# Row maxima of a vision layer in tiles of 512 and 288 columns, and a bank for the turned shifts in the ring

## What was changed

The maxima of a row of 3136 keys are taken in five tiles of 512 and two of 288 columns instead of seven of 448. The order of the tiles is given by a table for each chunk of queries (28 tiles, seven turns of four) in which the two heads of a pair alternate. In a step, the third and fourth tile now come after all eight score products instead of between and behind them. The turned shifts get a place of their own in the ring, behind the first four tiles of the next maxima, so each group uses 701 places. In the last block of queries, four tiles go with each of the 25 steps, from the first one, and the turn comes at the second step. VectorE reduces the first four tiles ahead of its copy of the turned rows.

```diff
-    assert MAXES % SB == 1 and STEPS % PB == 1 and GROUPS == SB == PB
-    first_bank = [(g - 1) % SB for g in range(GROUPS)]
+    TURN = PER_STEP
+    assert (MAXES + 1) % SB == 2 and STEPS % PB == 1 and GROUPS == SB == PB
+    first_bank = [2 * ((g - 1) % GROUPS) % SB for g in range(GROUPS)]
+    WIDE, NARROW = 512, 288
+    assert 5 * WIDE + 2 * NARROW == TOKENS
+    ROUND = GROUP * TILES
+    turns = [[(0, NARROW), (1, WIDE), (0, WIDE), (1, WIDE)], [(1, NARROW), (0, WIDE), (1, WIDE), (0, WIDE)]] * 3
+    turns.append([(0, NARROW), (1, NARROW), (0, WIDE), (1, WIDE)])
+    of_round, reached = [], {(r, e): (0, 0) for r in range(PAIRS) for e in range(2)}
+    for e, width in sum(turns, []):
+        r = 0 if reached[0, e][0] < TILES else 1
+        m, at = reached[r, e]
+        of_round.append((r, m, e, at, width))
+        reached[r, e] = m + 1, at + width
+    assert all(v == (TILES, TOKENS) for v in reached.values())
...
-        turn_ps = s_ps[0:GROUP * CHUNKS, 0, 0:CHUNK].bitcast(BF16)
...
-            j, e = divmod(t, 2)
-            j, m = divmod(j, TILES)
-            return (*divmod(j, PAIRS), m, e)
+            return (t // ROUND, *of_round[t % ROUND])
+        def place(t):
+            return t if t < TURN else t + 1
+        def bank(g, i):
+            return (first_bank[g] + i) % SB
+        def turn_ps(g):
+            return s_ps[0:GROUP * CHUNKS, bank(g, TURN), 0:CHUNK].bitcast(BF16)
...
-            def score_max(g, base, t):
-                k, r, m, e = of_tile(t)
+            def wait_bank(q, i):
+                o = i - SB
+                if o < 0:
+                    pe.wait_ge(s_read, q * MAXES + (i + 1))
+                elif o == TURN:
+                    pe.wait_ge(rows_done, q + 1)
+                else:
+                    pe.wait_ge(s_read, q * MAXES + ((o if o < TURN else o - 1) + 1 + SB))
+            def score_max(g, q, t):
+                k, r, m, e, first, width = of_tile(t)
                 at = slice(e * HALF_ROWS, e * HALF_ROWS + MAX_ROWS)
-                pe.wait_ge(s_read, base + (t + 1))
-                nc.tensor.matmul(s_ps[:, (first_bank[g] + t) % SB, 0:TILE], A[g][at, r, 0, k * CHUNK:(k + 1) * CHUNK],
-                                 B[g][at, r, 0, m * TILE:(m + 1) * TILE], start=True, stop=True).then_inc(s_full, 1)
+                wait_bank(q, place(t))
+                nc.tensor.matmul(s_ps[:, bank(g, place(t)), 0:width], A[g][at, r, 0, k * CHUNK:(k + 1) * CHUNK],
+                                 B[g][at, r, 0, first:first + width], start=True, stop=True).then_inc(s_full, 1)
...
-            def turn(n):
-                pe.wait_ge(lo_done, n + 1)
+            def turn(g, q, alone):
+                pe.wait_ge(lo_done, q + 1)
+                if not alone:
+                    wait_bank(q, TURN)
                 for s in range(2):
-                    mm = nc.tensor.transpose(turn_ps[:, s * CHUNK:(s + 1) * CHUNK], shift[:, s, :], ident[:])
+                    mm = nc.tensor.transpose(turn_ps(g)[:, s * CHUNK:(s + 1) * CHUNK], shift[:, s, :], ident[:])
                 mm.then_inc(turned, 1)
             def first():
                 pe.sem_inc(pv_done, PB)
+                for t in range(TURN):
+                    score_max(1, 0, t)
                 pe.wait_ge(ident_cast, 1)
                 pe.wait_ge(cleared, 1 + GROUPS + 2)
-                turn(0)
-                pe.wait_ge(rows_done, 1)
-                for t in range(LEAD):
+                turn(1, 0, False)
+                for t in range(TURN, LEAD):
                     score_max(1, 0, t)
             def body(b, g, n, left):
...
                         step = it * CHUNKS + k
                         last = it == TILES - 1
                         if not last:
-                            mg, base = ng, n * MAXES
+                            mg, q = ng, n
                             tiles = range(LEAD + PER_STEP * step, LEAD + PER_STEP * (step + 1)) if left else range(0)
                         else:
-                            mg, base = nng, (n + 1) * MAXES
-                            tiles = range(LEAD * (k - 2) // (CHUNKS - 2), LEAD * (k - 1) // (CHUNKS - 2)) if left == 2 and k >= 2 else range(0)
+                            mg, q = nng, n + 1
+                            tiles = range(PER_STEP * k, PER_STEP * (k + 1)) if left == 2 else range(0)
                         ready = n * (PAIRS * STEPS) + (PAIRS * step + 1)
-                        if last and left == 2 and k == 2:
+                        if last and left == 2 and k == 0:
                             pe.wait_ge(qk_in[nng], (after(b, g) + int(nng == 2)) * QK_LOADS)
                             if nng == 2:
                                 pe.wait_ge(bias_in, BIAS_LOADS)
-                            pe.wait_ge(rows_done, n + 2)
+                        if last and left and k == TURN // PER_STEP:
+                            turn(nng, n + 1, left == 1)
                         for t in tiles[0:2]:
-                            score_max(mg, base, t)
-                        pe.wait_ge(p_done, ready)
-                        for s in range(SETS):
-                            for e in range(2):
-                                mm = score(g, it, k, 0, e, s)
-                        mm.then_inc(st_full, 1)
-                        if last and left and k == 1:
-                            turn(n + 1)
-                        for t in tiles[2:3]:
-                            score_max(mg, base, t)
-                        pe.wait_ge(p_done, ready + 1)
-                        for s in range(SETS):
-                            for e in (1, 0):
-                                mm = score(g, it, k, 1, e, s)
-                        mm.then_inc(st_full, 1)
-                        for t in tiles[3:]:
-                            score_max(mg, base, t)
+                            score_max(mg, q, t)
+                        sides = (1, 0) if len(tiles) and of_round[tiles[0] % ROUND][2] else (0, 1)
+                        for r in range(PAIRS):
+                            pe.wait_ge(p_done, ready + r)
+                            for s in range(SETS):
+                                for e in sides:
+                                    mm = score(g, it, k, r, e, s)
+                            mm.then_inc(st_full, 1)
+                        for t in tiles[2:]:
+                            score_max(mg, q, t)
                         if before is not None:
                             values(g, n, *before)
...
-            def tiles(g, n, ts):
+            def tiles(g, q, ts):
                 if ts[0] == 0:
-                    dve.wait_ge(max_done, n + 1)
+                    dve.wait_ge(max_done, q + 1)
                 for t in ts:
-                    k, r, m, e = of_tile(t)
-                    dve.wait_ge(s_full, n * MAXES + (t + 1))
-                    nc.vector.reduce_max(tile_max[:, e, r, k, m:m + 1], s_ps[:, (first_bank[g] + t) % SB, 0:TILE], axis=AX.X).then_inc(s_read, 1)
+                    k, r, m, e, first, width = of_tile(t)
+                    dve.wait_ge(s_full, q * MAXES + (t + 1))
+                    nc.vector.reduce_max(tile_max[:, e, r, k, m:m + 1], s_ps[:, bank(g, place(t)), 0:width], axis=AX.X).then_inc(s_read, 1)
                 if ts[-1] == MAXES - 1:
-                    dve.wait_ge(s_read, n * MAXES + (MAXES + SB))
+                    dve.wait_ge(s_read, q * MAXES + (MAXES + SB))
                     nc.vector.reduce_max(row_max[:].rearrange("p e r c -> p (e r c)"), tile_max[:].rearrange("p e r c m -> p (e r c) m"),
                                          axis=AX.X).then_inc(max_done, 1)
...
                 nc.vector.tensor_copy(shift[:, 0, :], neg[:]).then_inc(hi_done, 1)
                 dve.wait_ge(hi_done, n + 1)
                 nc.vector.tensor_tensor(shift[:, 1, :], neg[:], shift[:, 0, :], ALU.subtract).then_inc(lo_done, 1)
+            def turned_rows(g, n):
                 dve.wait_ge(turned, n + 1)
                 at_least(dve, shift_in, n * 128)
-                nc.vector.tensor_copy(shift_rows[:].rearrange("r s t -> r (s t)"), turn_ps[:, :]).then_inc(rows_done, 1)
+                nc.vector.tensor_copy(shift_rows[:].rearrange("r s t -> r (s t)"), turn_ps(g)[:, :]).then_inc(rows_done, 1)
             def first():
                 shifts(0, 0)
-                tiles(1, 0, range(LEAD))
+                tiles(1, 0, range(TURN))
+                turned_rows(1, 0)
+                tiles(1, 0, range(TURN, LEAD))
             def body(b, g, n, left):
                 ng, nng = (g + 1) % GROUPS, (g + 2) % GROUPS
                 if left:
                     tiles(ng, n, range(LEAD, MAXES))
                     shifts(ng, n + 1)
+                    if left == 2:
+                        tiles(nng, n + 1, range(TURN))
+                    turned_rows(nng, n + 1)
                 if left == 2:
-                    tiles(nng, n + 1, range(LEAD))
+                    tiles(nng, n + 1, range(TURN, LEAD))
```

## The program it belongs to

```python
h = tok(x, W, b)                                        # (4, 3136, 192)
q, k, v = heads(layernorm(h))                           # 12 heads of 16
scores = einsum('bhid,bhjd->bhij', q, k) / sqrt(16) + chebyshev_bias
probs = softmax(scores, axis=-1)
ctx = einsum('bhij,bhjd->bhid', probs, v)
h = h + ctx
h = h + ffn(layernorm(h))
```

## The kernel as it stood

| | before |
|---|---|
| time, median of 3 runs | 6011.49 us |
| profiled execution, its own time | 6003.04 us |
| its span | 6001.3 us |
| PE busy | 5741.0 us (96%) |
| VectorE (DVE) busy | 5197.2 us (87%) |
| ScalarE (ACT) busy | 4037.2 us (67%) |
| granted TensorE clock, mean | 0.921 of full speed |

### Profiler output for the unedited kernel

How to read it: one execution, slowest core, us unless ns; L and a number is a source line. 1 busy time by engine, 2 the same in 40 slices (tenths; PEclk the granted TensorE clock), 3 DMA queues, 4 the chain that set the end, 5 groups by cost and what they waited for, 6 DMA issues and landing times. The chain is left out here.

```text
span 6001.3 us, 130719 instructions
## 1 busy us (share of the span) xinstructions
PE 5741.0 (96%) x44912; PEld 2060.3 (34%) x44912; DVE 5197.2 (87%) x9694; ACT 4037.2 (67%) x4877; POOL 194.9 (3%) x151
## 2 busy tenths in 40 slices
PE   7899999999999999999999999999999999999666
PEld 5333323333333333333333333333333333211344
DVE  4677789999999999999999999999999999700488
ACT  3111117777777777777777777777777777899367
POOL 2000100000000000000000000000000000000221
PEclk8555559999999999999999999999999999999878
DMA  6532140020030020300301203003012000000511
GB/s 166 118 83 64 64 77 11 6 45 5 7 43 6 18 32 6 45 5 7 43 6 19 31 6 44 5 7 43 6 21 28 6 6 4 6 6 6 179 53 41
DMA packets 193553, 205.97 MB, mean 34 GB/s; under 512 B 57250, under 2 KB 171365, under 8 KB 192869
## 3 DMA queue, kind: packets, MB, share of 16 engines
q1 hardware_dynamic: 189352, 188.15, 15.1%
q10 hardware_dynamic: 3584, 9.64, 0.5%
HBM read 117.87 MB, written 79.23 MB: 33 GB/s over the span
## 5 line engine op out<-in xcount | busy, mean ns | idle before, releaser
L820 ACT ACTIVATE P<-st_ps 128x896 f32<-128x896 f32 x4200 | 3624.0, 915 | 1088.4 <-PE st_ps L724 1082.9
L846 DVE TENSOR_REDUCE tile_max<-s_ps 128x1 f32<-128x448 f32 x7700 | 4266.1, 618 | 88.6 <-PE s_ps L719 34.9
L724 PE MATMUL st_ps<-A,B 64*128 64x448 bf16 x16800 | 2322.3, 350 | 18.2 <-issue 3.1
L719 PE MATMUL s_ps<-B,A 63*128 63x448 bf16 x7700 | 2103.0, 360 | 24.1 <-DVE tile_max L846 16.9
L733 PE MATMUL o_ps<-P,V 128*17 128x448 f32 x16800 | 1986.0, 545 | 0.9 <-ACT P L820 0.9
L719 PEld LDWEIGHTS s_ps<-B,A 63*128 63x128 bf16 x7700 | 546.9, 93 | 2097.3 <-DVE tile_max L846 1856.5
L724 PEld LDWEIGHTS st_ps<-A,B 64*128 64x128 bf16 x16800 | 937.3, 95 | 631.4 <-ACT P L820 251.1
L471 DVE TENSOR_REDUCE tile_max<-s_ps 128x1 f32<-128x448 f32 x700 | 404.2, 619 | 192.8 <-PE s_ps L339 190.4
L733 PEld LDWEIGHTS o_ps<-P,V 128*17 128x17 f32 x16800 | 279.0, 95 | 463.5 <-issue 433.3
L1072 DVE RECIPROCAL rec<-c_ps 112x48 f32<-112x48 f32 x28 | 12.4, 442 | 399.9 <-PE c_ps L1015 396.7
L533 ACT CAST parts<-qk_ps 128x448 bf16<-128x448 f32 x84 | 44.7, 532 | 333.7 <-PE qk_ps L362 333.7
(11 more groups left out here) (122 smaller groups left out, 1709.2 us busy)
## 6 DMA issues: line engine op xcount, KB each, us to landing
qk_scratch<-parts SPq DMA_DIRECT2D x84, 336.0 KB, 2.2
A<-qk_scratch SPq DMA_DIRECT2D x288, 98.0 KB, 6.5
B<-qk_scratch SPq DMA_DIRECT2D x288, 98.0 KB, 7.4
ctx_scratch<-ctx_sb SPq DMA_DIRECT2D x84, 224.0 KB, 2.0
cx<-ctx_scratch SPq DMA_DIRECT2D x28, 672.0 KB, 5.4
v_scratch<-v_sb SPq DMA_DIRECT2D x28, 357.0 KB, 4.1
V<-v_scratch SPq DMA_DIRECT2D x12, 816.0 KB, 13.6
pe_sb<-in_pe SPq DMA_DIRECT2D x28, 336.0 KB, 4.7
```

What stands on the lines that cost most here:

```text
L719: nc.tensor.matmul(s_ps[:, (first_bank[g] + t) % SB, 0:TILE], A[g][at, r, 0, k * CHUNK:(k + 1) * CHUNK], B[g][at, r, 0, m * TILE:(m + 1) * ...
L724: return nc.tensor.matmul(st_ps[:, r, e, 0:TILE], B[g][at, r, s, k * CHUNK:(k + 1) * CHUNK], A[g][at, r, s, it * TILE:(it + 1) * TILE], st ...
L820: nc.scalar.activation(P[:, (g + step) % PB, r, :, :], st_ps[:, r, :, 0:TILE], ACT.Exp).then_inc(p_done, 1)
L846: nc.vector.reduce_max(tile_max[:, e, r, k, m:m + 1], s_ps[:, (first_bank[g] + t) % SB, 0:TILE], axis=AX.X).then_inc(s_read, 1)
```

## Timing with the edit

Run time went down by 2.7%.

With the change the kernel takes 5849.45 us (median of 4 runs, 5835.33 to 5852.43); the kernel before took 6012.17 us beside it. The ratio is 0.9725, with a 95% interval of 0.9708 to 0.9742: 163 us less, where the prediction had 20 us.

What follows compares the result with a forecast made beforehand. The prediction took VectorE's reductions to bound the attention, their work unchanged, and counted only idle time removed at changes of group: 11 x 1.81 is 20 us. Taking most of that gave 5992 us, range 5972 to 6014.

Steps and rivals of the forecast that it cites:

- that VectorE sets the pace, with a reduction every 562 ns: During the attention, VectorE's reductions of 448 columns follow every 562 ns (224.22 us for 399) and bound it; ScalarE has slack.
- the 34.9 us: Waits for tiles over the attention, 34.9 us over 27; 14 us counted as removed at group changes, the rest left standing.
- Its other sign, 1856.5 us: TensorE's weight loads in front of the score tiles wait 1856.5 us for the banks of maxima, read as VectorE setting the pace.
- The new widths remove no VectorE work: In a round, 28 reductions and the same columns remain, so the sum of VectorE's reduction times stays.
- The term for the changes of group: At ten changes of group and the attention's start, VectorE's waits of 0.54 and 1.27 us go: 11 x 1.81 is 20 us.
- The way to slower that it named: Eight score products in a row and less ring work with two 288 tiles: 36 us lost, 6027 us; slower has chance 0.15.
- the 0.13 us that the prediction priced: In the turn with two tiles of 288, 0.13 us of 0.4 us less cover becomes a wait in each of 275 rounds.

## Looking back

### Why the prediction was wrong

**The main cause, which the prediction missed.** A step takes four tiles: products of TensorE, each reduced to row maxima by VectorE, in a ring of three PSUM banks. In the kernel before, each step was a circle through two engines: first tile on TensorE, its reduction on VectorE, the fourth tile (same bank, since the ring has three), the products with the values, and then the first tile of the next step. At the median that is 396 + 625 + 58 + 290 + 879 = 2248 ns, and none of the five parts has slack: in 1622 of 1628 steps the fourth tile starts within 60 ns of the reduction that frees its bank. The change makes the first tile of each four narrow: its reduction takes 448 ns in place of 625, the fourth tile no longer waits (it starts 142 ns after the release of its bank at the median, and within 60 ns in 8 of 1628 steps), and the step falls to 2159 ns, a round of 28 tiles from 15.73 to 15.13 us. Without slack the new circle would be some 330 + 457 + 57 + 308 + 879 = 2031 ns, shorter than the step, so it no longer binds. That is an estimate; its first two parts are those of the run with the old order of products, where the narrow reduction does wait for its tile.

The runs show it. With the ring place for the turned shifts and the old order of products in both, the kernel took 5994.7 us with seven tiles of 448 and 5841.04 us with the new widths: 154 us by the widths alone. With seven tiles of 448 put back, and all the rest of the change kept, it took 5997.29 us, 148 us more than with the change. With the same widths, but the narrow tile last of its four, it took 6052.99 us, 204 us more than the change, and its step of 2275 ns is the same circle, 424 + 692 + 57 + 223 + 879 ns, again without slack.

**The step that failed: that VectorE sets the pace, with a reduction every 562 ns.** The 562 ns were a mean over 399 reductions. Read one by one, the starts lie 541, 530, 531 and 645 ns apart at the median, so a mean of 562 hid a wait of 115 ns for the first tile of each step. VectorE's own pace for tiles of 448 is 530 ns, or 14.9 us a round of 28, not 15.73. From the wrong pace it followed that the widths could win nothing, and the forecast had only the 20 us at the changes of group.

**Why the profile seemed to say so.** VectorE looked busy with reductions for 98.7% of a stretch of 223 us. But a reduction is on record for 615 ns while the next can start after 530, so records overlap by some 85 ns, and a start that is 115 ns late leaves a hole of about 30 ns. The profile's page did carry the sign: 88.6 us of idle time in front of the reductions, of which only 34.9 us were put down to a releaser. The other 54 us are 28 ns in each of 1925 steps, and the waits behind them were about 115 ns in each, some 220 us. The prediction used the 34.9 us and did not ask what the other 54 us were.

Its other sign, 1856.5 us in which TensorE's weight loads wait for the banks of maxima, misled as well. In one step of the kernel before (first tile at 1601.14 us, fourth at 1602.22) the rows of the loads, with the idle time in front of them, are these:

```profile
1601.14 0.10 PEld L719 LDWEIGHTS s_ps<-B,A 63*128 63x128 bf16 x2 [0.74 <-DVE tile_max L846]
...
1602.22 0.09 PEld L719 LDWEIGHTS s_ps<-B,A 63*128 63x128 bf16 x1 [0.20 <-DVE tile_max L846]
```

The 0.74 us stand in front of the first tile, whose bank had been free for 695 ns at the median; only the 0.20 us stand in front of the fourth, which did wait for its bank. With the change 1468.4 us of this sum remain, though the fourth tile no longer waits.

**"The new widths remove no VectorE work" was right, and beside the point.** Taken by start to start, 288 columns take 365 ns, 448 take 530 and 512 take 598; two of 288 and five of 512 come to 3720 ns, seven of 448 to 3710 ns. The widths save VectorE nothing; they change which reduction stands in the circle. The prediction compared sums and not places.

**How long a reduction takes.** The Trainium skill's page "VectorE: DVE Perf Modes", in "The TRN2 errata — SBUF-src ops pay a fixed extra latency per instruction", gives 120 cycles plus, where no faster mode applies, one per element for VectorE from PSUM; as an estimate at its 0.96 GHz that is 592 ns for 448 columns and 658 for 512. The records here are 615 and 681 ns long, and the starts 530 and 598 ns apart, so the figure is near the time of one reduction and some 60 ns too long for a row of them. In "The DRAIN you can't avoid" the same page of the Trainium skill says that "the next op does not start until the 8-stage pipe empties", and adds that a next op that is not held starts earlier. The reductions of this trace start earlier, some 85 ns ahead of the last one's end.

**The term for the changes of group was right where it was counted, and came back in part elsewhere.** The prediction took 1.81 us from each of eleven changes, 20 us. Both waits did go: with the ring place for the turned shifts alone, tiles of 448 and the old order, the ten changes took 22.9 us in place of 45.1. But the kernel took 5994.7 us against 6007.01 us, 12 us less: the first 100 tiles of the groups took 7.1 us more, and the gaps behind them 4.1 us more, and the forecast put both at nothing. What makes them longer is not shown.

**The way to slower that it named did not come.** It feared eight score products in a row, with less work in the ring in the turn with two narrow tiles. With the old order and the new widths the kernel took 5841.04 us, the same as with the change, so the order costs nothing that shows. A wait in that turn is there, though: the hole on record is 0.15 us in each round, and by start to start VectorE waits 236 ns (601 in place of 365), more than the 0.13 us that the prediction priced. Against the kernel before it is no loss, since there the seven turns of a round held a wait of 115 ns each, 805 ns. With the old order the turn also holds a wait, 184 ns, so the new order is not what makes it.

**What stays open.** After the change TensorE's steps are 2174 ns, or some 2085 ns in the turn with two narrow tiles, together 15.13 us a round, while VectorE's reductions would need 20 x 598 + 8 x 365 ns = 14.88 us. And in 95 of 100 steps each of the four tiles starts 85 ns or more after its bank is free, so TensorE hardly waits for a bank any more. So TensorE's own order of work seems to set the step now; no run took work from it to show that.

### What to carry to other kernels

Read the engine that seems to set the pace start to start, one instruction at a time: where its records overlap, it can look fully busy and still wait in each step, and a mean interval hides that. In a ring of n buffers follow one step as a circle (fill, read, the fill that takes the same buffer, what is queued behind it, the next fill): its parts add up to the step in any case, so ask whether each is at its shortest, and which buffers lie free for long. Where no part has slack, what counts is the one operation that stands in the circle, and making that one smaller at the cost of others can pay though the sum of the work stays. Test it by moving the short piece to another place with the work unchanged.

### What the runs showed of the hardware

- VectorE's max over 288, 448 and 512 columns of PSUM fp32 is on record for 448, 615 and 681 ns, but the next one starts 365, 530 and 598 ns after the last when its tile is there: some 83 to 85 ns of each overlap. Had the prediction known it, it would have seen 14.9 us a round as VectorE's need.
- Behind a wait the pace changes a little: the reduction of 448 columns that waited is on record for 624 or 625 ns in place of 615, and the next starts 541 or 542 ns after it in place of 530.
- From the end of a reduction to the start of the matmul that waited for its bank it took 56 to 58 ns; from the start of a matmul of 448 columns to the start of the reduction that waited for it, 396 or 397 ns; 424 ns at 512 columns, and 330 ns at 288 (with the old order of products).
